# A quantized transformer layer on eight cores: in the attention loop, the matmul with V emitted one tile later, and one conversion on GpSimd

## What was changed

The matmuls with V of a tile, the scaling that empties their PSUM columns and the maximum over its result become a function, `emit_av`. It is called for tile `ti - 1` at the end of iteration `ti`, and for the last tile after the loop; its code is as it was. And the second of the two conversions of each half, int32 to bf16 with -128 added, is emitted on GpSimd in place of VectorE.

```diff
+        def emit_av(ti):
+            pst, pkey = (psA, "psA") if ti % 2 == 0 else (psB, "psB")
+            rb, rkey = rT[ti % 2], f"rT{ti % 2}"
+            def f_av(t, pst=pst, rb=rb):
+                for j in range(NT):
+                    ins = t.matmul(pst[:, 0:128], rb[:, j * 128:(j + 1) * 128],
+                                   v_tm[:, j * 128:(j + 1) * 128],
+                                   start=(j == 0), stop=(j == NT - 1))
+                return ins
+            P.op("tensor", f_av, reads=[rkey, "v_tm"], writes=[pkey], tag=f"B{h}A{ti}")
+            P.op("scalar", (lambda pst=pst, ti=ti: lambda s: s.activation(
+                out=y_raw[:, ti * 128:(ti + 1) * 128], in_=pst[:, 0:128],
+                func=AF.Identity, scale=colSi[:, ti:ti + 1]))(),
+                 reads=[pkey, "colSi"], writes=["y_raw"], tag=f"B{h}Y{ti}")
+            P.op("vector", (lambda ti=ti: lambda v: v.tensor_reduce(
+                out=colMy[:, ti:ti + 1], in_=y_raw[:, ti * 128:(ti + 1) * 128],
+                axis=AX.X, op=ALU.max, apply_absolute_value=True))(),
+                 reads=["y_raw"], writes=["colMy"], tag=f"B{h}M{ti}")
+
         for ti in (range(NT) if bcut >= 3 else []):
...
-                P.op("vector", (lambda hf=hf: lambda v: v.tensor_scalar(
+                P.op("gpsimd", (lambda hf=hf: lambda g: g.tensor_scalar(
                     out=r_bf[:, hf * 1024:(hf + 1) * 1024], in0=i32b[:, 0:1024],
                     scalar1=-128.0, scalar2=None, op0=ALU.add))(),
                      reads=["i32b"], writes=["r_bf"], tag=f"B{h}2{ti}{hf}")
...
-            def f_av(t, pst=pst, rb=rb):
...
-                 reads=["y_raw"], writes=["colMy"], tag=f"B{h}M{ti}")
+            if ti > 0 and bcut >= 3:
+                emit_av(ti - 1)
+        if bcut >= 3:
+            emit_av(NT - 1)
```

## What the kernel has to compute

```python
def act_quant(x):
    scale = 127.0 / jnp.clip(jnp.max(jnp.abs(x), axis=-1, keepdims=True), EPS)
    q = jnp.clip(jnp.round(x * scale), -128.0, 127.0) / scale
    return x + jax.lax.stop_gradient(q - x)
...
    # B, T, C = 8, 2048, 2048; H = 16 heads of D = 128
    xq = act_quant(x)
    q = act_quant(heads(bit_linear(xq, Wq)))
    k = act_quant(heads(bit_linear(xq, Wk)))
    v = act_quant(heads(bit_linear(xq, Wv)))
    scores = jnp.einsum('bhtd,bhsd->bhts', q, k) * (1.0 / math.sqrt(D))
    w = act_quant(jax.nn.softmax(scores, axis=-1))
    y = act_quant(jnp.einsum('bhts,bhsd->bhtd', w, v))
    y = y.transpose(0, 2, 1, 3).reshape(B, T, C)
    y = act_quant(bit_linear(y, Wp))
...
    x = x + attn(layernorm(x))
    x = x + ffn(layernorm(x))     # gate, up and down with 5632 hidden, 8-bit weights
```

## Baseline

| | |
|---|---|
| time, median of 2 runs | 12359.68 us (12354.98 to 12364.38) |
| the profiled execution | 12353.55 us, its span 12352.0 us |
| spans of the 8 cores | 12167.9 to 12352.0 us |
| PE busy | 3832.9 us (31%) |
| DVE busy | 3726.4 us (30%) |
| ACT busy | 1273.5 us (10%) |
| POOL (GpSimd) busy | 231.9 us (2%) |

### Profiler output for the unedited kernel

The page is one execution under the profiler, slowest core; times in us unless marked ns, Lnnn a source line. Parts: engine busy times, 40 slices in busy tenths (PEclk is TensorE's granted clock), DMA queues, the critical chain, the costliest instruction groups (busy, mean ns, idle before and its releaser), DMA issues.

```text
span 12352.0 us, 67493 instructions; the slowest of 8 cores (12167.9 to 12352.0 us)
## 1 busy us (share of the span) xinstructions
PE 3832.9 (31%) x18704; PEld 1921.5 (16%) x18704; DVE 3726.4 (30%) x7717; ACT 1273.5 (10%) x2058; POOL 231.9 (2%) x367
## 2 busy tenths in 40 slices
PE   0000000002222222222222222222261989989322
PEld 0000000001111111111111111111120434434100
DVE  0233110044433444434444344443442000010122
ACT  3100000011111111111111111111102000000000
POOL 0000000000000000000000000000000000000000
PEclk9999999996555555555555555555585999999665
DMA  6444667751111111111111111111135212131343
GB/s 172 146 135 153 214 202 143 142 130 36 29 30 35 28 29 29 30 35 28 29 29 30 35 28 29 29 30 35 31 114 101 46 57 66 50 121 34 64 103 95
DMA packets 1426004, 896.85 MB, mean 73 GB/s; under 512 B 1308336, under 2 KB 1308384, under 8 KB 1405152
## 3 DMA queue, kind: packets, MB, share of 16 engines
q1 hardware_dynamic: 1370112, 598.85, 22.2%
q0 software_dynamic: 55520, 293.68, 7.8%
HBM read 403.76 MB, written 192.94 MB: 48 GB/s over the span
## 4 chain that ended last, share of the span: by engine, by line
DMA 31%; PE 30%; DVE 25%; issue 7%; SPq 3%; ACT 2%; DVEq 1%; ACTq 0%; POOL 0%; POOLq 0%
DMA ar<-ar 12%; PE psA L764 5%; PE psB L773 5%; DVE smalls L571 5%; DMA ar<-wd 3%; DVE ar L587 3%; DVE ar L590 3%; PE psA L487 3%; DMA ar<-wdT 3%; PE psB L487 2%; DMA ar<-wg 2%; DMA ar<-wu 2%; DVE ar L534 2%; SPq L399 2%; PE psB L803 2%
## 5 line engine op out<-in xcount | busy, mean ns | idle before, releaser
L487 PE MATMUL psA<-ar 128*128 128x384 bf16 x2048 | 416.3, 365 | 3344.6 <-DMA ar<-ternv 2923.5
L487 PEld LDWEIGHTS psA<-ar 128*128 128x128 bf16 x2048 | 218.3, 108 | 3523.6 <-issue 3419.8
L606 PE MATMUL psA<-ar 128*128 128x128 bf16 x2048 | 238.7, 310 | 1595.4 <-DMA ar<-ar 1595.4
L606 PE MATMUL psB<-ar 128*128 128x128 bf16 x2048 | 238.8, 308 | 1568.5 <-DMA ar<-ar 1568.5
L764 PE MATMUL psA<-ar 128*128 128x512 bf16 x2816 | 616.8, 380 | 295.7 <-DMA ar<-wgb 295.7
L773 PE MATMUL psB<-ar 128*128 128x512 bf16 x2816 | 615.0, 379 | 0.0
L615 DVE TENSOR_REDUCE smalls<-ar 128x1 f32<-128x128 bf16 x256 | 73.2, 286 | 1697.3 <-ACT ar L611 1697.3
L785 DVE SCALAR_TENSOR_TENSOR ar<-psB,smalls,ar 128x1024 bf16<-128x1024 f32 x88 | 113.0, 1284 | 1422.2 <-PE psB L773 1413.5
L587 DVE TENSOR_SCALAR ar<-ar,smalls 128x1024 int32<-128x1024 f32 x512 | 385.6, 753 | 431.7 <-ACT ar L581 384.9
L606 PEld LDWEIGHTS psA<-ar 128*128 128x128 bf16 x2048 | 208.4, 144 | 1705.2 <-issue 1705.2
L606 PEld LDWEIGHTS psB<-ar 128*128 128x128 bf16 x2048 | 208.3, 142 | 1674.0 <-issue 1674.0
(11 more groups left out here) (148 smaller groups left out, 4701.6 us busy)
## 6 DMA issues: line engine op xcount, KB each, us to landing
ar<-wg SPq DMA_DIRECT2D x88, 512.0 KB, 5.8
ar<-wu SPq DMA_DIRECT2D x88, 512.0 KB, 5.5
ar<-wd SPq DMA_DIRECT2D x80, 512.0 KB, 3.8
ar<-wq SPq DMA_DIRECT2D x64, 512.0 KB, 4.6
ar<-wk SPq DMA_DIRECT2D x64, 512.0 KB, 4.6
ar<-wv SPq DMA_DIRECT2D x64, 512.0 KB, 4.6
ar<-wp SPq DMA_DIRECT2D x64, 512.0 KB, 4.6
ar<-x POOLq DMA_DIRECT2D x32, 1024.0 KB, 7.0
```

What stands on the lines that cost most here:

```text
L487: ins = t.matmul(pst[:, 0:384], xq_fm[:, j * T + ti * 128:j * T + (ti + 1) * 128], ternT[:, j * 384:(j + 1) * 384], start=(j == 0), stop=( ...
L606: ins = t.matmul(pst[:, 0:128], rb[:, j * 128:(j + 1) * 128], v_tm[:, j * 128:(j + 1) * 128], start=(j == 0), stop=(j == NT - 1))
```

## Forecast, written ahead of the run

One chain of waits per tile bounds the kernel; its period falls 5.1 us to 10.7 us, over 15 periods in 16 heads 1,225 us, about 25 us given back: 12,360 - 1,200 = 11,160 us, range 10,950 to 11,480 us.

## Measured

The edit saved 7.3% of the run time.

| | before | after |
|---|---|---|
| time, median | 12364.53 us (10 runs) | 11474.84 us (11 runs) |
| time / time before | | 0.9275, 95% interval 0.9228 to 0.9321 |
| span of the profiled execution | 12352.0 us | 11470.4 us |
| granted clock of TensorE, whole span | 0.743 | 0.748 |
| between two tiles' maxima, mean of the 240 distances within heads | 15.80 us | 11.88 us |

Some executions of every kernel take up to 3% longer, with a lower granted clock on the cores of one die (here up to 12504.46 and 11785.55 us); the ratios leave out those that are clearly longer, and for the two experiments with only one execution that is free of this, that one is given, which is also the profiled one.

The account below looks back on a forecast made before the run.

Parts of the forecast that it names:

- no engine but a chain of waits bounds the loop: Attention loop: each tile's operations wait on one another before the next score matmuls; 15.81 us per tile, about 4,050 us.
- a new circle remains: Attention loop: score matmuls of tile t+1 need the scaling of tile t-1, which waits for tile t's reciprocal; about 9.3 + P.
- The sum for that circle: Tile period from one row maximum to the next: about 9.3 us plus P, one GpSimd conversion; 10.7 us in all.
- the GpSimd conversion: Int32 to bf16 conversion moved off VectorE: P, estimated at 1.4 us, twice the 0.69 us on VectorE.
- The rival in which the kernel ends slower: Int32 buffer, conversions and transpose form a circle of 5.4 + 2P, slower if P exceeds 5.2 us; chance of slower 0.03.
- limit of "about 3.5 us" for the conversion: In the new circle, the transpose has room beside it while one GpSimd conversion stays under about 3.5 us.
- example of 6 us per conversion: With GpSimd conversions of 6 us, the circle of int32 buffer, conversions and transpose makes the kernel take about 12,870 us.

## Review

### Why the prediction was right, and where a step was off

The main cause of the measured 0.9275 is the V matmuls emitted one tile later. Before, each tile of 128 queries went through one closed chain of 15.80 us, and 4.2 us of transpose and 1.87 us of V matmuls lay in it. With the later V matmuls alone, both conversions left on VectorE, the kernel took 11078.09 us, 0.8946 of before, and the distance of the tiles fell to 10.41 us. The other half of the change cost time. The conversion on GpSimd alone, in the old order, took 13435.84 us, with 20.05 us per tile. Both together gave 11474.84 us and 11.88 us per tile: some 1,276 us won by the first part in the spans, 394 us given back by the second.

Point by point:

- The step that no engine but a chain of waits bounds the loop held. Taking work off VectorE won nothing; taking the transpose and the V matmuls out of the chain won 5.4 us per tile. The granted clock of TensorE played no part: over the head stage it was 0.58 of full speed before and 0.57 after, and the score matmuls into `psA` took 624 and 621 ns on average.
- The step that a new circle remains, through the scaling of tile t-1 that waits for the reciprocal of tile t, held. In the trace after, the V matmuls ended at 3052.79 us and the scaling began at 3055.82, after the reciprocal. Splitting the name of the reciprocals by even and odd tile removed that wait. The distance went from 11.88 to 11.15 us with the conversion on GpSimd, where the one row buffer `r_bf`, filled by GpSimd and emptied by the transpose, became the bound, and from 10.41 to 8.30 us with it on VectorE.
- The sum for that circle, 9.3 us plus one GpSimd conversion, was nearly right: 11.89 us measured less 2.77 is 9.12. The stretch from the maximum to the reciprocal came out 0.27 us shorter than the sum had it, 9.25 us against 9.52 with a conversion of 2.77 us: each of the two VectorE conversions that left took about 0.1 us of gap with it. The rest, from the reciprocal to the next maximum, came out 0.14 us longer, 2.64 against 2.50.
- The term that was mis-sized is the GpSimd conversion. It was estimated at 1.4 us, twice the 0.69 us of VectorE; it measured 2.77 us, four times. That is 1.4 us per tile over 240 tiles, about 330 us, and with the two conversions in the tail of each head some 370 us. The forecast was 11,160 us, 315 us under the measured time. With 2.77 us in place of 1.4 the same sum gives 12,360 - 240 x 3.74 + 16 x 4.2 (two conversions of 2.77 us for two of 0.69) = about 11,530 us, 0.5% from the measured time. So that the measured time still fell into the range, 5 us under its upper end of 11,480, was partly luck: with the conversion at its measured size the forecast's own sum lies above that end, and the 0.2 us per tile that the circle came out shorter, some 43 us, took back most of the excess.
- The rival in which the kernel ends slower needed a conversion of over 5.2 us, through the circle of the int32 buffer, two conversions and the transpose. That circle exists: it came out at 11.23 us once the wait for the sums was gone. At 2.77 us per conversion it lay just under the circle that did bind, 11.2 against 11.9 us. The forecast priced it at 5.4 us plus two conversions, which makes 10.9 us, 0.3 too little. Its limit of "about 3.5 us" for the conversion, under which the transpose has room, does not follow from its own two sums (with P for the conversion, 9.3 + P = 5.4 + 2P at P = 3.9); from the measured circles it comes out at 3.4. And for its example of 6 us per conversion the same terms give about 12,910 us (240 periods 1.6 us longer, 32 conversions in the tails 5.3 us longer), not 12,870. No run had a conversion of that length.

The Trainium skill, GPSIMD Engine Reference, section 4.1 "Engine selection", says of elementwise work that one-input operations are roughly line-rate on GpSimd. By that and the 1.2 GHz of its section 1, an estimate is 0.85 us for these 1024 elements per partition; by the best case of about 1.8 cycles per element in its section 3.1 the estimate is 1.54 us. This case's trace does not agree with line-rate, and it lies above the best case too: the conversion from int32 to bf16 took 2768 ns. The measurement decides.

### What to carry to other kernels

When every engine of a loop is under half busy, write down the closed chain of one iteration and ask which pieces can run under the next iteration; emitting the consumer of a slow transfer one iteration later took 5.4 of 15.8 us out of this one. A piece that stays in the chain should stay on its fastest engine, however idle another is: here the offload to an engine at 2% made the chain 1.5 us longer. After such a shift, look again at every name that both iterations share, since a dependence by name that was free in the old order (the reciprocals' one name) can close the new chain; here two names for it were worth 2.1 us per tile.

### What the runs showed of the hardware

- A GpSimd conversion of 128 x 1024 from int32 to bf16 with one added constant took 2763 to 2769 ns over 512 instances, four times the 694 ns of VectorE.
- Its time did not depend on what VectorE did beside it. The first conversion of a tile runs while VectorE is idle, the second beside the reciprocal and the small maximum over the output; with the name of the reciprocals split, 240 of the row maxima from PSUM ran beside it too. All of the conversions took 2.77 us, and the VectorE operations beside them took their usual 0.16, 0.29 and 2.29 us. No VectorE conversion ran at the same time as one on GpSimd, so nothing is shown of that pair.
- The hand-over between the two engines was short: 0.16 us from the end of the VectorE conversion to the start on GpSimd (3051.48 to 3051.64), and 0.18 us back (3054.41 to 3054.59). VectorE's own rows alone show the two hand-overs and the conversion together: 3.11 us from the end of one of its conversions to the start of the next.
